# GpSimd's two copies of group 24's sums: an added wait on the last group's differences

## The chip, the cores and the metric

The kernel runs on one core of one Trainium2 chip. The metric is the device time of that core in microseconds (us), the median over several executions; less is better. The core's engines are TensorE (PE, its weight loads PEld), VectorE (DVE), ScalarE (ACT), GpSimd (POOL) and SyncE (SP), which issues DMA transfers. SBUF is the on-chip memory of 128 partitions, PSUM the accumulators' memory.

## The reference, cut to what matters

A graph of 3125 nodes with 32 features and 53125 edges, sorted by their target, goes through two layers. Layer 0 is a tensor-product message pass, layer 1 a graph attention (8 heads) with a small feed-forward network. The change touches layer 1:

```
alpha = leaky_relu(a_src[src] + a_dst[dst])
m     = segment_max(alpha, dst)
ea    = exp(alpha - m[dst])
attn  = ea / segment_sum(ea, dst)
out   = segment_sum(xp[src] * attn, dst)
```

## The kernel before

Each of the 128 partitions holds 416 consecutive edges, which are handled in 26 groups of 16 (g = 0 to 25; `G16` is 26). Since the edges are sorted by target, the segment maximum and the segment sums are running scans along a partition that restart where the target changes. The maximum is kept as it runs, so the sums of a piece are scaled by an exponential of the maximum's growth (the "decays").

For one group of layer 1 the engines do this:

- GpSimd gathers the source rows of the group's 16 edges, one indirect DMA each (L399).
- VectorE, in `exponents(g)`: logits (L730), leaky ReLU (L687), the running maximum `m` by a scan (L738), the maximum before each edge with the penalty of a new segment (L739), and both differences at once (L740), which raises `diffs_ready`.
- ScalarE, in `group_ready(g)`: the values into PSUM (L1041), the exponentials of the differences (L1034), a column of weights (L1072), the carried sums (L1063), the decays in four pieces (L1057). `keep_max(g)` copies the maximum out (L1048) and raises `m_taken`.
- VectorE multiplies values by weights (L749) and scans the sums in four pieces (L760). For the last group both are done piece by piece, in `last_run_sums` (L770, L774).
- ScalarE copies the scanned sums, turned to edge order, into `sums1_by_edge[g % 2]` (L1079, 128x2112 twice a group), and SP stores that buffer to DRAM (L341).

The end differs. The sums of group 24 are copied out not by ScalarE but by GpSimd, in two copies of 128x2112 (L408), after its last gather and a small memset (L402); each raises `late_taken`, for which SP waits before it stores group 24. The last group's sums are copied by ScalarE in four pieces (L1111) and stored in two halves (L345). GpSimd goes on with a memset (L410), waits for all stores, and gathers rows of the sums back: first those of the runs that cross partitions (`end_rows`, L359, waited for by VectorE's L796), then, after a write of merged rows (L416), the 25 gathers for the nodes (L359). The attention output, the feed-forward network and the norms follow, up to the end at 1396.5 us.

Each engine's program runs in the order written; `wait_ge` on a semaphore holds all that stands behind it on that engine. In SBUF, area_a holds `sums1_by_edge`, area_b the sums `z_` that are scanned, area_e the logits, maxima and differences; `banks` is PSUM, with the values and decays.

Of the kernel before, what the change touches and what calls it, by code (L numbers as in the profile page):

```python
# [53 lines left out]
G16 = J // 16  # L54
# [10 lines left out]
def tensor_network(nc, x, src, dst_ext, dst_ends, emb, vec, weight, w1rep, w_units, w_units_e, unit_kinds, sum_k, ident, tri,  # L65
# [13 lines left out]
    with ExitStack() as ctx:  # L79
# [156 lines left out]
        x1_ready, weighed, weights_kept, pen1_ready, diffs_ready, m_carried = sem("x1_ready"), sem("weighed"), sem("weights_kept"), sem("pen1_ready"), sem("diffs_ready"), sem("m_carried")  # L236
# [117 lines left out]
        @block.gpsimd  # L354
        def _(pool):
            pool.memset(zero_tile, 0.0).then_inc(zero_set, 1)

            def gather_row(to, table, index, last_row, semaphore):
                pool.indirect_dma_start(to, None, table, bass.IndirectOffsetOnAxis(ap=index, axis=0),  # L359
                                        bounds_check=last_row, oob_is_err=False).then_inc(semaphore, 16)  # L360

            pool.wait_ge(tables0, 16)
            gather_row(carry_in[:], node_table0, dst_s[:, 0:1], NP - 1, carry0)
            def gather_source(j):
                c = j // TC
                if j % TC == 0 and c >= AHEAD:
                    pool.wait_ge(src_copied, c - AHEAD + 1)
                pool.indirect_dma_start(xs_ring[:, c % AHEAD, j % TC, :], None, node_table0,  # L368
                                        bass.IndirectOffsetOnAxis(ap=src_s[:, j:j + 1], axis=0)).then_inc(src_landed[c % AHEAD], 16)

            pool.wait_ge(consts, CONSTS)
            for j in range(2 * TC):
                gather_source(j)
            pool.wait_ge(bounds_ready, 1)
            pool.wait_ge(zeroed, 16)
            for a in range(A):
                pool.indirect_dma_start(at_starts0, bass.IndirectOffsetOnAxis(ap=start_i[:, a:a + 1], axis=0), grouped[:, a, :],  # L377
                                        None, bounds_check=EP - 1, oob_is_err=False).then_inc(scattered0, 16)
            for j in range(2 * TC, J):
                gather_source(j)  # L380
            pool.wait_ge(zeroed1, 16)
            pool.wait_ge(sums0_out, 16 * G16)
            pool.wait_ge(agg_set, 1)
            for k, part in enumerate(thirds):
                for a in range(part.start, part.stop):
                    gather_row(agg[:, a, :], sums0, end_i[:, a:a + 1], EP - 1, ended0[k])
            for k, part in enumerate(thirds):
                pool.wait_ge(table1_ready, k + 1)
                for a in range(part.start, part.stop):
                    pool.indirect_dma_start(at_starts1, bass.IndirectOffsetOnAxis(ap=start_i[:, a:a + 1], axis=0), dnode[:, a, :],  # L390
                                            None, bounds_check=EP - 1, oob_is_err=False).then_inc(scattered1, 16)
            pool.wait_ge(tables1, 96)
            gather_row(carry_in[:, 0:HEADS], node_table1, dst_s[:, 0:1], NP - 1, carry1)
            for j in range(J):
                g = j // 16
                if j % 16 == 0 and g >= SLOTS:
                    pool.wait_ge(x1_ready, g - SLOTS + 1)
                    pool.wait_ge(diffs_ready, g - SLOTS + 1)
                pool.indirect_dma_start(rows1[:, g % SLOTS, j % 16, :], None, src_table1,  # L399
                                        bass.IndirectOffsetOnAxis(ap=src_s[:, j:j + 1], axis=0)).then_inc(rows1_landed[g % SLOTS], 16)  # L400

            pool.memset(end_rows, 0.0).then_inc(agg_set, 1)  # L402
            late = G16 - 2
            pool.wait_ge(m_taken, late + 1)
            for half in range(2):
                pool.wait_ge(scanned1, 4 * late + 2 * half + 2)
                rows = slice(Z1 // 2 * half, Z1 // 2 * half + Z1 // 2)
                pool.tensor_copy(sums1_by_edge[late % 2][:, :, rows], z_[late % 3].rearrange("p (n j) -> p j n", j=17)[:, 1:17, rows]).then_inc(late_taken, 1)  # L408
            pool.wait_ge(z_taken, 2 * G16 - 4)
            pool.memset(agg1[:, :, Z1:SUM1], -BIG).then_inc(agg_set, 1)  # L410
            pool.wait_ge(agg_set, 3)
            pool.wait_ge(sums1_out[0], 8 * G16)
            pool.wait_ge(sums1_out[1], 8 * G16 + 16)
            gather_row(end_rows, sums1, head_end[:, 0:1], EP - 1, heads_landed)
            pool.wait_ge(merged_ready, 1)
            pool.indirect_dma_start(sums1, bass.IndirectOffsetOnAxis(ap=head_end[:, 0:1], axis=0), merged,  # L416
                                    None, bounds_check=EP - 1, oob_is_err=False).then_inc(merged_out, 16)
            pool.wait_ge(merged_out, 16)
            for k, part in enumerate(thirds):
                for a in range(part.start, part.stop):  # L420
                    gather_row(agg1[:, a, :], sums1, end_i[:, a:a + 1], EP - 1, ended1[k])
# [1041 lines left out]
```

## Time and profile before

| | |
|---|---|
| median of 3 runs | 1399.86 us (1397.52 to 1401.16) |
| the profiled execution, its own time | 1398.31 us |
| its span, first to last instruction | 1396.5 us |
| VectorE busy | 1091.8 us (78%) |
| GpSimd busy | 947.4 us (68%) |
| ScalarE busy | 716.4 us (51%) |
| TensorE busy | 629.2 us (45%) |

The busy time of an engine is that of its instructions, waits left out. The profiled execution is one of its own; its time is the span and about 1.8 us around it.

### The profile page before, as it was taken

What the parts mean: (1) busy time and instruction counts of PE and PEld (TensorE: products, weight loads), DVE (VectorE), ACT (ScalarE), POOL (GpSimd) and SP (SyncE); (2) the same over time, 40 slices, a digit from 0 to 9 for tenths busy, and PEclk for the clock granted to TensorE, in tenths of its full rate; (3) what the DMA queues carried; (4) which work ended last, traced back from release to release, by engine and by line L of the source; (5) the groups of instructions that cost most, each with busy time, mean ns of one, the idle gap of its engine ahead of it and who ended that gap; (6) DMA issues with size and microseconds to landing.
All of it is one profiled execution on the core that took longest, in us unless ns stands there. A gap on an engine that the chain in (4) does not pass through costs nothing.

```text
span 1396.5 us, 13561 instructions
## 1 busy us (share of the span) xinstructions
PE 629.2 (45%) x4173; PEld 274.2 (20%) x4173; DVE 1091.8 (78%) x1218; ACT 716.4 (51%) x1166; POOL 947.4 (68%) x945
## 2 busy tenths in 40 slices
PE   6229999999999999999110000000000000000086
PEld 5213333333333333333000000000000000000085
DVE  9617999999999999999433887777788777779175
ACT  0024555555555565554101577667677666766031
POOL 0777777777777777771577777777777777774340
PEclk9999999999999999999555555555555555555596
DMA  9031111211112112110112144344433433444320
GB/s 295 11 87 25 39 39 40 47 40 39 40 40 47 39 40 43 36 39 20 23 27 63 35 132 147 98 133 148 147 129 102 148 129 102 147 147 152 90 61 12
DMA packets 74609, 111.05 MB, mean 80 GB/s; under 512 B 41761, under 2 KB 61261, under 8 KB 71210
## 3 DMA queue, kind: packets, MB, share of 16 engines
q1 hardware_dynamic: 44154, 88.50, 17.7%
q0 software_dynamic: 30384, 21.69, 9.8%
q8 instruction: 34, 0.56, 0.2%
q14 instruction: 37, 0.30, 0.1%
HBM read 34.78 MB, written 75.45 MB: 79 GB/s over the span
## 4 chain that ended last, share of the span: by engine, by line
POOL 32%; issue 23%; PE 22%; DVE 17%; ACT 3%; DMA 2%; POOLq 0%; DVEq 0%; ACTq 0%; SPq 0%
POOL area_b L399 27%; PE banks L1232 9%; DVE area_b L591 6%; PE banks L1242 4%; PE banks L1212 2%; DVE area_b L570 2%; POOL at_starts L377 2%; PE banks L1190 1%; POOL agg L359 1%; POOL at_starts L390 1%; ACT area_a L916 1%; DVE area_b L572 1%; PE banks L1326 1%; DVE area_a L576 1%; DVE area_a L615 1%
## 5 line engine op out<-in xcount | busy, mean ns | idle before, releaser
L368 POOL DMA_INDIRECT area_a<-node_table,src_s x416 | 433.7, 1043 | 126.8 <-issue 119.5
L399 POOL DMA_INDIRECT area_b<-src_table,src_s x416 | 397.6, 956 | 126.8 <-issue 126.5
L591 DVE TENSOR_TENSOR area_b<-banks,area_b 128x1024 f32<-128x1024 f32 x312 | 370.4, 1215 | 17.6 <-PE banks L1232 14.2
L1232 PE MATMUL banks<-area_b 32*128 32x512 f32 x1248 | 290.7, 652 | 8.4 <-DVE area_b L591 5.5
L1311 PE MATMUL banks<-ident_s,chain_area 128*8 128x128 f32 x1 | 0.4, 377 | 576.8 <-DVE chain_area L785 576.8
L760 DVE TENSOR_TENSOR_SCAN area_b<-banks,area_b 128x1122 f32<-128x1122 f32 x100 | 241.2, 2474 | 0.9
L1079 ACT ACTIVATE area_a<-area_b 128x2112 f32<-128x2112 f32 x48 | 188.2, 3920 | 0.0
L1242 PE MATMUL banks<-area_b 128*32 128x512 f32 x1248 | 167.5, 610 | 0.0
L1057 ACT ACTIVATE banks<-area_e 128x1056 f32<-128x1056 f32 x104 | 107.0, 1045 | 48.7 <-DVE area_b L760 46.4
L936 ACT ACTIVATE area_b<-banks 128x512 f32<-128x512 f32 x104 | 61.5, 591 | 122.8 <-PE banks L1212 122.8
L1232 PEld LDWEIGHTS banks<-area_b 32*128 32x128 f32 x1248 | 94.2, 186 | 140.2 <-issue 50.5
L749 DVE TENSOR_TENSOR area_b<-banks,area_e 128x4096 f32<-128x4096 f32 x25 | 110.6, 4424 | 9.7 <-ACT area_e L1034 9.7
L1220 PE MATMUL banks<-area_b 10*128 10x512 f32 x208 | 117.2, 643 | 0.0
L1311 PEld LDWEIGHTS banks<-ident_s,chain_area 128*8 128x8 f32 x1 | 0.1, 83 | 577.0 <-DVE chain_area L785 577.0
L1212 PE MATMUL banks<-ident_s,area_a 128*128 128x128 f32 x416 | 69.6, 291 | 77.7 <-DVE area_a L576 74.6
L1041 ACT ACTIVATE banks<-area_b 128x512 f32<-128x512 f32 x26 | 26.8, 1031 | 129.8 <-DMA area_b<-src_table,src_s 129.8
L730 DVE TENSOR_TENSOR area_e<-area_b,area_a 128x128 f32<-128x128 f32 x26 | 10.1, 389 | 100.7 <-DMA area_b<-src_table,src_s 100.7
L943 ACT ACTIVATE area_b<-banks 128x512 f32<-128x512 f32 x104 | 61.8, 594 | 37.4 <-PE banks L1220 37.4
L1212 PEld LDWEIGHTS banks<-ident_s,area_a 128*128 128x128 f32 x416 | 44.5, 143 | 165.7 <-issue 94.5
L961 ACT ACTIVATE area_b<-banks 128x192 f32<-128x192 f32 x104 | 28.7, 328 | 91.0 <-PE banks L1253 91.0
L359 POOL DMA_INDIRECT agg<-sums,end_i x25 | 25.3, 1012 | 48.5 <-issue 48.5
L582 DVE TENSOR_TENSOR_SCAN area_a<-area_a 128x544 f32<-128x544 f32 x26 | 33.3, 1280 | 24.9 <-ACT area_a L908 24.9
(235 smaller groups left out, 1082.0 us busy)
## 6 DMA issues: line engine op xcount, KB each, us to landing
sums<-area_a SPq DMA_DIRECT2D x25, 2176.0 KB, 7.0
at_starts<-area_a SPq DMA_DIRECT2D x1, 6656.0 KB, 21.9
area_a<-node_table,src_s POOLq DMA_INDIRECT x416, 2.4
area_a<-at_starts SPq DMA_DIRECT2D x26, 256.0 KB
sums<-area_a SPq DMA_DIRECT2D x26, 256.0 KB, 2.1
area_b<-src_table,src_s POOLq DMA_INDIRECT x416
area_b<-emb SPq DMA_DIRECT2D x104, 20.0 KB
at_starts<-zero_f SPq DMA_DIRECT2D x1, 1664.0 KB, 10.0
```

Source lines behind the costliest of these rows:

```text
L368: pool.indirect_dma_start(xs_ring[:, c % AHEAD, j % TC, :], None, node_table0, bass.IndirectOffsetOnAxis(ap=src_s[:, j:j + 1], axis=0)).th ...
L399: pool.indirect_dma_start(rows1[:, g % SLOTS, j % 16, :], None, src_table1, bass.IndirectOffsetOnAxis(ap=src_s[:, j:j + 1], axis=0)).then_ ...
L591: dve.tensor_tensor(prod[:, c % 4, ORDER[o]], rep[:, n % 2], hid[:, c % 2, :].unsqueeze(1).to_broadcast([P, 2, CE]), ALU.mult).then_inc(pr ...
L749: dve.tensor_tensor(z[g % 3][:, :, 0:C, 1:17], x_by_c[k].unsqueeze(1).to_broadcast([P, HEADS, C, 16]), w[k].unsqueeze(2).to_broadcast([P, ...
L760: dve.tensor_tensor_scan(of, f_[n % 2], of, 0.0, ALU.mult, ALU.add).then_inc(scanned1, 1)
L943: act.activation(hid[:, c % 2, :], hidden_p, ACT.Relu, scale=(2.0 / 10.0 / K) ** 0.5).then_inc(hidden_ready, 1)
L1057: act.activation(f[n % 2][:, :, :, 1:17], dif[g % 2][:, 1, 2 * q:2 * q + 2].unsqueeze(2).to_broadcast([P, 2, C1, 16]), ACT.Exp).then_inc(d ...
L1079: act.activation(sums1_by_edge[k][:, :, rows], z_[g % 3].rearrange("p (n j) -> p j n", j=17)[:, 1:17, rows], ACT.Copy).then_inc(z_taken, 1)
L1212: ins = pe.transpose(turned_x[:, P * t:P * t + P], x_rows[:, c // RING % 2, TC * (c % RING) + t, :], ident_s[:])
L1220: pe.matmul(hidden_p, w1_s, emb_ring[:, c % RING, :], start=True, stop=True).then_inc(hidden_done, 1)
L1232: ins = pe.matmul(rep[:, n % 2, k, :], w_u[rows, slot, :], x_t[rows, c % 2, :], start=True, stop=True)
L1242: ins = pe.matmul(features[C * tile:C * tile + C, :], sumk_s[:, r, :], prod[:, (2 * m + tile // 2) % 4, r, tile % 2, :], start=o == 0, sto ...
```

## The change

GpSimd's two copies of group 24's sums (L408) waited for the scanned sums and for `m_taken` of group 24. Now they also wait until `diffs_ready` has reached 26, that is until VectorE has written the differences of group 25 (L740). Nothing else is changed.

```diff
             pool.memset(end_rows, 0.0).then_inc(agg_set, 1)
             late = G16 - 2
             pool.wait_ge(m_taken, late + 1)
+            pool.wait_ge(diffs_ready, G16)
             for half in range(2):
                 pool.wait_ge(scanned1, 4 * late + 2 * half + 2)
                 rows = slice(Z1 // 2 * half, Z1 // 2 * half + Z1 // 2)
```

## Rows read from the trace of the kernel before

**Rows 1.** The page: busy us (share of the span) xinstructions of each engine.

```profile
PE 629.2 (45%) x4173; PEld 274.2 (20%) x4173; DVE 1091.8 (78%) x1218; ACT 716.4 (51%) x1166; POOL 947.4 (68%) x945
```

**Rows 2.** The chain that ended last, 1264 to 1312 us: start, us, what.

```profile
1268.40 4.11 DVE area_e L738
...
1272.53 3.83 DVE area_e L739
...
1294.96 6.50 DMA sums<-area_a
...
1302.31 2.91 DMA area_e<-sums,head_end
```

**Rows 3.** The timeline, VectorE in group 24: start us, us, engine, line, operation.

```profile
1252.04 0.44 DVE L738 TENSOR_TENSOR_SCAN area_e<-area_e 128x136 f32<-128x136 f32 x1
1252.52 0.29 DVE L739 TENSOR_TENSOR area_e<-area_e 128x128 f32<-128x128 f32 x1
1252.84 0.42 DVE L740 TENSOR_TENSOR area_e<-area_e 128x256 f32<-128x256 f32 x1
```

**Rows 4.** All instances of line 738: duration ns min/median/max, first and last start.

```profile
L738 DVE TENSOR_TENSOR_SCAN area_e<-area_e x26: 440/441/4098, 765.4 to 1268.4; 128x136 f32<-128x136 f32 x26
```

**Rows 5.** The timeline, all engines, after group 24 (in brackets: idle before, its releaser).

```profile
1267.82 0.40 ACT L1048 ACTIVATE area_a<-area_e 128x128 f32<-128x128 f32 x1
1267.95 8.61 SPq L341 DMA_DIRECT2D sums<-area_a  x2
...
1268.13 1.03 ACT L1041 ACTIVATE banks<-area_b 128x512 f32<-128x512 f32 x1
1268.29 7.91 POOL L408 COPY area_a<-area_b 128x2112 f32<-128x2112 f32 x2 [2.63 <-ACT area_a L1048]
1268.40 4.10 DVE L738 TENSOR_TENSOR_SCAN area_e<-area_e 128x136 f32<-128x136 f32 x1
1272.53 3.82 DVE L739 TENSOR_TENSOR area_e<-area_e 128x128 f32<-128x128 f32 x1
...
1276.39 0.42 DVE L740 TENSOR_TENSOR area_e<-area_e 128x256 f32<-128x256 f32 x1
1276.85 0.31 ACT L1034 ACTIVATE area_e<-area_e 128x128 f32<-128x128 f32 x1 [7.69 <-DVE area_e L740]
...
1278.19 1.23 DVE L770 TENSOR_TENSOR area_b<-banks,area_e 128x1024 f32<-128x1024 f32 x1 [1.38 <-ACT area_b L1063]
1279.45 2.49 DVE L774 TENSOR_TENSOR_SCAN area_b<-banks,area_b 128x1122 f32<-128x1122 f32 x1
...
1282.96 0.40 ACT L1048 ACTIVATE area_a<-area_e 128x128 f32<-128x128 f32 x1
...
1288.66 6.67 SPq L345 DMA_DIRECT2D sums<-area_a  x2
...
1292.91 2.02 ACT L1111 ACTIVATE area_a<-area_b 128x1056 f32<-128x1056 f32 x1 [1.62 <-DVE area_b L774]
```

**Rows 6.** Windows: start:end, length, busy PE, PEld, DVE, ACT, POOL, clock, DMA share, GB/s.

```profile
1274.00:1276.00 2.00, 0.00 (x0) 0.00 (x0) 2.00 (x1) 0.00 (x0) 2.00 (x1) 0.50 0.00 0
1276.00:1278.00 2.00, 0.00 (x0) 0.00 (x0) 0.78 (x2) 1.12 (x4) 0.41 (x2) 0.50 0.65 279
1276.00:1284.00 8.00, 0.00 (x0) 0.00 (x0) 6.52 (x6) 5.11 (x8) 0.41 (x2) 0.50 0.66 280
1288.00:1290.00 2.00, 0.00 (x0) 0.00 (x0) 2.00 (x2) 1.36 (x2) 0.00 (x0) 0.50 0.18 55
1288.00:1295.00 7.00, 0.63 (x3) 0.34 (x3) 6.06 (x8) 4.67 (x3) 0.00 (x0) 0.50 0.57 154
...
1295.00:1302.00 7.00, 0.12 (x2) 0.03 (x1) 1.16 (x2) 0.00 (x0) 0.00 (x0) 0.50 0.61 164
```

**Rows 7.** Line 341's stores, 1240 to 1300 us: SP's own time in ns, starts, landing.

```profile
L341 SPq DMA_DIRECT2D sums<-area_a x3: 320/320/320, 1244.1 to 1276.2; - x3
...
DMA to landing us min/median/max: 6.6/7.0/7.2
```

## Prediction, made before the changed kernel was run

> **What bounds the kernel now.** I began with the page's busy shares, to see whether one engine is the bound [rows 1]. No engine is: VectorE (DVE) works 78% of the span and GpSimd (POOL) 68%, and the second half of the kernel waits by turns on gathers and on VectorE. An average over the span says nothing about a wait that is added in the last 130 us, so I went to the chain that ended last, in order of time, for the stretch in which group 24 and group 25 of layer 1 are finished [rows 2]. The reader is to see that the chain there is VectorE's, almost without a gap: the running maximum of group 25 (L738), the max plus penalty (L739), the differences (L740), then through ScalarE's exponentials to the multiplications and running sums of the last group, its last piece copied out by ScalarE (L1111), to the store of the second half of the sums (6.50 us) and GpSimd's gather of the head rows (L359 at 1302.31). Whatever is saved or lost in L738 to L740 moves everything behind it.
>
> Two of these steps look wrong in length: L738 has 4.11 us and L739 3.83 us in the chain. To know what they cost undisturbed I took the same three instructions one group earlier from the timeline [rows 3]: 0.44, 0.29 and 0.42 us, with starts 0.48 and 0.32 us apart. The instances of L738 as a line confirm that this is the rule: 26 of them, median 441 ns, and a single long one of 4098 ns, the last [rows 4]. So group 25 alone is disturbed. The timeline of that stretch says by what [rows 5]: GpSimd's two copies L408 run from 1268.29 for 7.91 us, about 3.95 us each, so the first ends near 1272.24 and the second at 1276.20. L738 starts 0.11 us after the first copy and ends at 1272.50. L739 starts inside the second copy and ends at 1276.35. L740, which starts after both, has its 0.42 us. Each of the two was held until a whole copy was through.
>
> **What the change does, part by part.** It adds one wait on GpSimd, for L740 of group 25. Nothing is removed and no work is added; the two copies and what follows them on GpSimd's queue move.
>
> *What goes.* With no copy running, L738 and L739 take 0.44 and 0.29 us: 4.10 - 0.44 = 3.66 us and 3.82 - 0.29 = 3.53 us, together 7.19 us [rows 3, 5]. L740 then starts at 1269.20 and ends at 1269.62. Is something else ready by then? L740's reader is ScalarE's exponential L1034, 0.04 us after it; ScalarE's last earlier instruction, L1041, starts at 1268.13 and takes 1.03 us, so it is free at 1269.16 [rows 5]. The margin is 0.46 us. The rest of the chain down to the first multiplication of the last group (L770, today at 1278.19) is ScalarE work that starts from L1034, so L770 starts at 1271.00.
>
> *Where the copies go.* They start about 0.07 us after L740, as they now do after ScalarE's L1048 (its end at 1268.22, theirs starts at 1268.29 [rows 5]): from 1269.69 to 1277.60, 1.4 us later than now. Queued behind them on GpSimd is a memset (L410, 0.27 us) and then the gather of the head rows, which waits for the last store, landing at 1294.96 + 6.50 = 1301.46 now [rows 2] and about 1294.3 then; 16 us of cover hide the later memset. The copies' reader is the store of group 24's sums on SP's queue (L341). Behind it in that queue are the two half stores of group 25 (L345), the first at 1288.66 now, 1281.47 then. The store of group 24 is issued at about 1277.65, so the queue order holds nobody.
>
> *Do those stores collide?* Data volumes come from the windows, length by DMA share [rows 6]. The store of group 24, issued at 1276.2 [rows 7], keeps the 16 DMA engines busy for 8 x 0.66 = 5.3 us; its first window's share of 0.65 puts the start of the data at 1276.7, 0.5 us after the issue. The first half store has 7 x 0.57 = 4.0 us of data, from 1289.64 (share 0.18), 1.0 us after its issue at 1288.66 [rows 5, 6]. The second has 7 x 0.61 = 4.3 us. Then: group 24's data from 1278.15 to 1283.45; the first half's may begin at 1282.45, so 1 us overlaps, and all of it is through by 1283.45 + 4.0 = 1287.45. The second half is issued at 1294.96 - 7.19 = 1287.77 and its data begin 1.0 us later. Cost: 0, with 1.3 us to spare; past that, each us comes off the gain.
>
> *One wait that comes nearer.* ScalarE's L1048 for group 25 overwrites a column block of the buffer that the store of group 23 reads; it waits for its landing. Issued at 1267.95 and landing in at most 7.2 us [rows 5, 7], that store is through by 1275.15. L1048 moves from 1282.96 to 1275.77. Margin 0.6 us; a miss would first eat ScalarE's own slack (it idles 1.62 us ahead of its last piece, L1111) [rows 5]. Cost: 0.
>
> *The open price: the copies beside the last group's work.* They now run beside L770 and L774. Not one copy of GpSimd overlaps these in the trace, so I bound it. One end is zero. The other is that of L738 and L739, held for as long as a copy lasts. The input column tells the cases apart: both held instructions read both inputs from area_e, in SBUF, and GpSimd's copy reads SBUF too (area_b); L770 and L774 take one input from banks, that is PSUM, and only one from SBUF [rows 5]. A read path that GpSimd's copy shares with VectorE's second SBUF input would hold L738 and L739 and leave these alone. I take zero: the held pair has a feature that the new neighbours lack. The other end: L770 would begin at 1271.00 in the first copy, be held to 1273.65 and end near 1274.9, L774 would be held to 1277.60 and end at 1280.1, against 1281.94 now. Even then 1.8 us are won.
>
> The Trainium skill, "SBUF — State Buffer", section "Who interferes with whom", says that a VectorE instruction with two SBUF inputs contends with a GpSimd instruction that reads SBUF, and that one with at most one SBUF input, outside the modes that use both ports, does not. The first half agrees with L738's 4.10 us against 0.44; the second no row here shows. By that rule the sum is 7.2 us; against it, 1.8 us.
>
> **The sum.** 7.19 us off 1398.31 us, the profiled execution (span 1396.5), gives 1391.1. The median of the runs shown is 1399.86, that is 1.55 above it, and the runs spread from 1397.52 to 1401.16; on the median the forecast is 1392.7 us, 0.51% less. About 0.3% (4.2 us) is what a measurement of this kernel can tell from no change.
>
> **The rivals.**
> (a) *A copy holds any instruction of VectorE.* Worked out above: 1.8 us won, 1398.0. For it: the only two VectorE instructions issued inside a copy were both held. Against it: both had the same kind of inputs, and only two is not a test.
> (b) *The copies are the ones held.* The same exclusion seen from the other side: from the first L770 on VectorE hardly pauses (0.03 us between L770 and L774), and its last L774, which ends at 1292.9 now, where ScalarE's last piece starts [rows 5], would end at 1285.7. If GpSimd gets a turn only then, the copies end at 1285.7 + 7.9 = 1293.6. From there the three stores need 0.5 + 5.3 + 4.0 + 4.3 us, and 6.50 - 1.0 - 4.3 = 1.2 us from the last data to landing, 15.3 in all, so the last lands at 1308.9 instead of 1301.46: 7.4 us slower, 1407.3. It decides from a definite point: no gain is left once the copies end after 1286.2, that is when they take 16.5 us instead of 7.9; at 20.7 us the kernel is slower by over 0.3%. Against it: in the one case seen the copy started first and VectorE was the one held; here too it would start first, in the 1.4 us in which VectorE waits for ScalarE.
> (c) *The copies are stretched a little*, by half, say: they end at 1281.5, group 24's data at 1287.3, the first half's at 1291.3, and the second half's start 2.6 us late. 4.6 us won, 1395.3.
> (d) *The stall is not the copies'*, so the change doesn't do what it says: the store of group 23 is issued at 1267.95 and might hold VectorE while it reads SBUF. Against it: the DMA engines are idle from 1274 to 1276 (share 0.00) while L739 is still held [rows 6], and 25 other L738 beside such stores and gathers have 0.44 us [rows 4]. Time: unchanged, 1399.9.
>
> **How the numbers follow.** Forecast 0.82; (a) 0.08; (b) 0.04; (c) 0.03; (d) 0.03. Faster is the forecast and (c), 0.85; same is (a) and (d), 0.11; slower is (b), 0.04. The forecast's own time carries the spread of the runs, some 1.8 us to either side, and about 1 us for the margins of 0.5 and 0.6 us above: 1389.5 to 1395.5. Stretched to take in (c) and a shift of the base it is 1389.5 to 1396.5; (a), (b) and (d) lie outside with 0.15.
>
> **What the next profile would show.** L738 and L739 of the last group at 0.44 and 0.29 us; the copies L408 starting within 0.1 us of L740's end, still 3.95 us each; the first L770 and L774 at 1.23 and 2.49 us inside them (held: (a)); the second L341 issued about 8.0 us after L740's end; the last L345 store still 6.5 us to its landing; the head gather L359 at about 1295.1. Longer copies would mean (b) or (c); a long L738 without a copy, (d). I would be wrong above all if one SBUF input is enough for VectorE and GpSimd to exclude each other.

## The result and the profile after

The changed kernel takes 1392.71 us (median of 7 runs, 1390.16 to 1394.15), the kernel before 1399.86 (7 runs, 1397.30 to 1401.16). The ratio is 0.9947 with a 95% interval of 0.9937 to 0.9956: 0.53% faster, 7.2 us. The profiled execution took 1393.45 us, with a span of 1391.6. From the added line on, numbers in the changed kernel are one higher: L738 before is L739 after, L408 is L409.

The timeline of the same stretch answers to [rows 5]: start us, us, engine, line, operation, and in brackets the idle time before.

```profile
1267.18 0.37 DVE L731 TENSOR_TENSOR area_e<-area_b,area_a 128x128 f32<-128x128 f32 x1
1267.34 0.41 ACT L1049 ACTIVATE area_a<-area_e 128x128 f32<-128x128 f32 x1
1267.46 9.94 SPq L341 DMA_DIRECT2D sums<-area_a  x2
...
1267.90 0.44 DVE L739 TENSOR_TENSOR_SCAN area_e<-area_e 128x136 f32<-128x136 f32 x1
1268.38 0.29 DVE L740 TENSOR_TENSOR area_e<-area_e 128x128 f32<-128x128 f32 x1
1268.70 0.42 DVE L741 TENSOR_TENSOR area_e<-area_e 128x256 f32<-128x256 f32 x1
1269.16 0.31 ACT L1035 ACTIVATE area_e<-area_e 128x128 f32<-128x128 f32 x1 [0.50 <-DVE area_e L741]
1269.27 7.78 POOL L409 COPY area_a<-area_b 128x2112 f32<-128x2112 f32 x2 [4.08 <-issue]
...
1270.50 1.23 DVE L771 TENSOR_TENSOR area_b<-banks,area_e 128x1024 f32<-128x1024 f32 x1 [1.37 <-ACT area_b L1064]
1271.76 2.49 DVE L775 TENSOR_TENSOR_SCAN area_b<-banks,area_b 128x1122 f32<-128x1122 f32 x1
1274.17 1.20 DVE L771 TENSOR_TENSOR area_b<-banks,area_e 128x1024 f32<-128x1024 f32 x1
...
1275.28 0.40 ACT L1049 ACTIVATE area_a<-area_e 128x128 f32<-128x128 f32 x1
1275.41 2.49 DVE L775 TENSOR_TENSOR_SCAN area_b<-banks,area_b 128x1122 f32<-128x1122 f32 x1
```

The two long instructions are gone: 0.44 and 0.29 us, where [rows 5] had 4.10 and 3.82. The copies start 0.15 us after L741's end, and beside them L771 and L775 keep 1.23 and 2.49 us. Nothing new is held.

In the kernel before, the first instruction of the same group (L730, now L731) is

```profile
1267.67 0.37 DVE L730 TENSOR_TENSOR area_e<-area_b,area_a 128x128 f32<-128x128 f32 x1
```

The chain that ended last shows the end of this stretch, as [rows 2] did before.

```profile
1285.22 2.03 ACT area_a L1112
1287.27 5.92 DMA sums<-area_a
...
1294.05 2.91 DMA area_e<-sums,head_end
```

The head gather starts at 1294.05 us instead of 1302.31, 8.26 us earlier. Of these, 7.20 us are the two instructions (from L731's start to L741's it is 1.52 us now; before, from 1267.67 to 1276.39, it was 8.72), 0.49 us were already there when the stretch began (L731 at 1267.18 against 1267.67), and 0.58 us came from the last store, which landed 5.92 us after its issue instead of 6.50. But the two spans differ by 4.9 us, not by 8.26. So in these two executions 3.4 us were lost behind the gather. The first row transposes of TensorE (L1326 before, L1327 after) are

```profile
1330.21 0.79 PE L1326 MATMUL banks<-ident_s,area_b 128*128 128x128 f32 x2 [22.13 <-DVE area_a L831]
```

```profile
1321.93 0.79 PE L1327 MATMUL banks<-ident_s,area_b 128*128 128x128 f32 x2 [22.11 <-DVE area_a L832]
```

From there to the end, which is called the tail below, it is 66.3 us before and 69.7 after. The granted clock says why. Windows of the kernel before, then of the changed one; the third number from the right is the clock, as a share of 2.4 GHz.

```profile
1330.00:1332.00 2.00, 1.79 (x8) 1.79 (x9) 2.00 (x3) 0.00 (x0) 1.61 (x2) 0.50 0.39 96
1332.00:1334.00 2.00, 2.00 (x15) 2.00 (x14) 0.41 (x1) 0.35 (x1) 1.39 (x3) 0.73 0.37 113
1334.00:1366.00 32.00, 31.46 (x277) 30.49 (x276) 21.18 (x42) 13.04 (x22) 9.02 (x9) 1.00 0.15 42
```

```profile
1322.00:1326.00 4.00, 4.00 (x19) 4.00 (x20) 2.13 (x2) 0.26 (x1) 3.09 (x4) 0.50 0.38 104
1326.00:1328.00 2.00, 2.00 (x18) 2.00 (x17) 0.62 (x3) 0.34 (x1) 1.70 (x2) 0.85 0.50 128
1328.00:1346.00 18.00, 18.00 (x162) 17.90 (x161) 14.40 (x29) 7.28 (x12) 7.10 (x8) 1.00 0.21 60
1346.00:1354.00 8.00, 7.47 (x35) 6.18 (x34) 4.77 (x8) 3.19 (x5) 0.00 (x0) 0.57 0.00 0
1354.00:1366.00 12.00, 11.42 (x103) 11.18 (x101) 3.89 (x10) 2.82 (x6) 0.00 (x0) 1.00 0.00 0
```

In both, TensorE meets the rows at 1.2 GHz (0.50) after 22.1 us of idle time. In the kernel before it is at 2.4 GHz some 2.9 us later (0.73 is the mean of a window in which it changed) and stays there through 1366; in the changed kernel's execution it needs 4.7 us, and between 1346 and 1354 it is at the lower level for most of the time, though TensorE was idle for 0.5 us only. By the two chains the slower start costs 0.9 us up to the node transposes (L1360, L1361), the fall 3.1 us up to the first norm (L839, L840), and 0.6 us of this come back behind it, together the 3.4 us. Whether this belongs to the change or to the execution is what half of the experiments ask.

### The profile page after: what moved, and what is told of

It is laid out like the page before. It is cut to its first block, busy times and chain, and to the rows that moved or that the text cites. A ratio compares the mean times of both kernels' runs of the same rounds, so it can differ in the third digit from the quotient of the medians.

```text
span 1391.6 us, 13561 instructions
## 1 busy us (share of the span) xinstructions
PE 631.1 (45%) x4173; PEld 277.3 (20%) x4173; DVE 1085.0 (78%) x1218; ACT 716.6 (51%) x1166; POOL 948.1 (68%) x945
## 4 chain that ended last, share of the span: by engine, by line
POOL 33%; issue 23%; PE 22%; DVE 16%; ACT 3%; DMA 2%; POOLq 0%; DVEq 0%; ACTq 0%; SPq 0%
POOL area_b L399 27%; PE banks L1233 9%; DVE area_b L592 6%; PE banks L1243 4%; PE banks L1213 2%; DVE area_b L571 2%; POOL at_starts L377 2%; PE banks L1191 1%; POOL agg L359 1%; POOL at_starts L390 1%; PE banks L1327 1%; ACT area_a L917 1%; DVE area_b L573 1%; PE banks L1328 1%; POOL area_a L368 1%
## 5 line engine op out<-in xcount | busy, mean ns | idle before, releaser
L731 DVE TENSOR_TENSOR area_e<-area_b,area_a 128x128 f32<-128x128 f32 x26 | 10.2, 392 | 101.5 <-DMA area_b<-src_table,src_s 101.5
```

## The experiments: what holds VectorE

**One copy waits, the other doesn't.** The edit, against the kernel before:

```diff
                 pool.wait_ge(scanned1, 4 * late + 2 * half + 2)
+                if half:
+                    pool.wait_ge(diffs_ready, G16)
```

> From the kernel before, with the new wait on the second of GpSimd's two copies only. Theory (a copy holds each VectorE instruction with two SBUF inputs for as long as it lasts): the first copy holds the scan of the maximum, so the last group's scan takes about 4.1 us as before, while the next instruction takes 0.29 us instead of 3.82; the head gather comes 3.5 us earlier than before, and the time falls by 3.5 us (0.25%). Rival (the stall needs both copies, or moves to the next instruction): both still long, no change; or the sum of the two stays 7.2 us.

Timeline, VectorE and GpSimd (L740 to L742 are the scan, the next instruction and the differences):

```profile
1268.98 3.90 POOL L410 COPY area_a<-area_b 128x2112 f32<-128x2112 f32 x1 [2.65 <-ACT area_a L1050]
1269.09 4.11 DVE L740 TENSOR_TENSOR_SCAN area_e<-area_e 128x136 f32<-128x136 f32 x1
1273.23 0.29 DVE L741 TENSOR_TENSOR area_e<-area_e 128x128 f32<-128x128 f32 x1
1273.55 0.42 DVE L742 TENSOR_TENSOR area_e<-area_e 128x256 f32<-128x256 f32 x1
```

One copy holds one instruction, and the other, which starts after L742, holds nothing: half of the change is half of the gain. From the group's first instruction to the head gather it is 31.14 us, 3.50 less than the 34.64 of the kernel before, as expected. The time is 1397.57 us (10 runs) against 1400.65 for the kernel before on the same chip (17 runs), ratio 0.9977 (0.9965 to 0.9988), that is 3.2 us (1.7 to 4.9).

**Memsets in place of the copies**, at the old early time. This kernel leaves out the sums of group 24.

```diff
-                pool.tensor_copy(sums1_by_edge[late % 2][:, :, rows], z_[late % 3]...[:, 1:17, rows])...
+                pool.memset(sums1_by_edge[late % 2][:, :, rows], 0.0).then_inc(late_taken, 1)
```

> From the kernel before, without the new wait, with the two copies replaced by memsets of the same output shape; the sums of group 24 are left out. Theory (the hold is on the SBUF read path that GpSimd shares with VectorE's second SBUF input): a memset reads nothing, so the last group's scan of the maximum takes 0.44 us and the next instruction 0.29 us although the memsets start as early as the copies did. Rival (any GpSimd instruction that uses SBUF holds VectorE): both are held until a memset ends, about 2 us each.

VectorE and GpSimd:

```profile
1267.81 3.66 POOL L408 MEMSET area_a<- 128x2112 f32 x2 [2.62 <-ACT area_a L1048]
1267.92 0.44 DVE L738 TENSOR_TENSOR_SCAN area_e<-area_e 128x136 f32<-128x136 f32 x1
1268.40 0.29 DVE L739 TENSOR_TENSOR area_e<-area_e 128x128 f32<-128x128 f32 x1
```

GpSimd is at work on area_a from 1267.81 to 1271.47 and both instructions of VectorE run inside it undisturbed. From the group's first instruction to the head gather it is 27.44 us, 7.20 less than before: the whole gain, without the new wait. It is GpSimd's reading of SBUF that holds, not its writing. (One execution, 1394.03 us.)

**The last group's values in SBUF.** In the changed kernel, ScalarE puts them there and not in PSUM, so the four multiplications of the last group have two SBUF inputs.

```diff
+        last_x = sb("last_x", [P, CE])
...
-                act.activation(x_by_c[g % 2], rows1[...]
+                to = last_x[:].rearrange(...) if g == G16 - 1 else x_by_c[g % 2]
+                act.activation(to, rows1[...]
...
-   dve.tensor_tensor(z[g % 3][:, heads, 0:C, 1:17], x_by_c[k].unsqueeze(1)...
+   dve.tensor_tensor(z[g % 3][:, heads, 0:C, 1:17], last_x[:].rearrange(...).unsqueeze(1)...
```

> From the changed kernel, with the values of the last group written by ScalarE to SBUF instead of PSUM, so that the last group's four multiplications have two SBUF inputs; the scans keep one. Theory (two SBUF inputs are what is held): the first multiplication starts in the first copy and is held to its end, about 2.9 us instead of 1.23; the second starts in the second copy and is held to its end, 1.2 us or a little more longer than now; the third and fourth keep 1.2 us, all scans 2.49 us. The chain is 2.5 to 3 us later than in the changed kernel. Rival (it is the two tiles in area_e, or that these instructions stand at the start of a copy, and not the count of SBUF inputs): all four multiplications keep 1.2 us.

VectorE and GpSimd:

```profile
1270.14 8.76 POOL L410 COPY area_a<-area_b 128x2112 f32<-128x2112 f32 x2 [4.11 <-issue]
1271.38 3.75 DVE L772 TENSOR_TENSOR area_b<-last_x,area_e 128x1024 f32<-128x1024 f32 x1 [1.38 <-ACT area_b L1066]
1275.16 2.50 DVE L776 TENSOR_TENSOR_SCAN area_b<-banks,area_b 128x1122 f32<-128x1122 f32 x1
1277.57 2.41 DVE L772 TENSOR_TENSOR area_b<-last_x,area_e 128x1024 f32<-128x1024 f32 x1
...
1282.43 1.20 DVE L772 TENSOR_TENSOR area_b<-last_x,area_e 128x1024 f32<-128x1024 f32 x1
```

The same multiplication, of the same size and at the same place, is now held (3.75 and 2.41 us instead of 1.23 and 1.20) while a copy runs, and takes 1.20 when none does; the scan with one input in PSUM keeps 2.50. That settles the open price. Two things came out larger than expected. The first multiplication took 3.75 us and not 2.9: 1.1 us of it lie behind the copy's end (1270.14 + 3.90 = 1274.04), nearly all that it takes when undisturbed (1.20), so next to nothing was done during the copy. And the second copy took longer, too, as all instances of its line show:

```profile
L410 POOL COPY area_a<-area_b x2: 3902/4400/4899, 1270.1 to 1274.0; 128x2112 f32<-128x2112 f32 x2
```

It was held for 1.0 us by the multiplication that had got in before it. So the exclusion works both ways: rival (b) names a real effect, which the changed kernel doesn't meet. (One execution, 1398.17 us. The multiplications' 2.52 and 1.21 us more fall on the chain, 3.7 us together where 2.5 to 3 were expected.)

**Four copies of half the size, without the wait.**

```diff
-            for half in range(2):
-                pool.wait_ge(scanned1, 4 * late + 2 * half + 2)
-                rows = slice(Z1 // 2 * half, Z1 // 2 * half + Z1 // 2)
-                pool.tensor_copy(...).then_inc(late_taken, 1)
+            for q in range(4):
+                pool.wait_ge(scanned1, 4 * late + q + 1)
+                rows = slice(Z1 // 4 * q, Z1 // 4 * q + Z1 // 4)
+                ins = pool.tensor_copy(...)
+                if q % 2:
+                    ins.then_inc(late_taken, 1)
```

> From the kernel before, without the new wait, with the two copies split into four of half the size. Theory (VectorE is held to the end of the copy that runs when it starts, and gets in between two copies): the scan of the maximum, the next instruction and the differences are each held by one copy of about 2 us; together they take some 5.5 to 6 us instead of 8.3, and the head gather comes 2 to 2.5 us earlier than before. Rival (VectorE is held until GpSimd has no copy left): the scan alone takes 8 us, and the sum is as before.

VectorE and GpSimd:

```profile
1268.44 8.25 POOL L408 COPY area_a<-area_b 128x1056 f32<-128x1056 f32 x4 [2.63 <-ACT area_a L1050]
1268.54 2.19 DVE L740 TENSOR_TENSOR_SCAN area_e<-area_e 128x136 f32<-128x136 f32 x1
1270.76 1.91 DVE L741 TENSOR_TENSOR area_e<-area_e 128x128 f32<-128x128 f32 x1
1272.70 2.11 DVE L742 TENSOR_TENSOR area_e<-area_e 128x256 f32<-128x256 f32 x1
```

Three instructions are held, each by one copy of 2.0 to 2.2 us, together 6.2 us instead of 8.3, and VectorE gets in between two copies that follow each other at once. From the group's first instruction to the head gather it is 32.41 us, 2.23 less than before. Here the loss is about the length of a single copy times the instructions that meet one. (One execution, 1396.83 us.)

**Each copy done three times**, in the changed kernel.

```diff
-                pool.tensor_copy(...).then_inc(late_taken, 1)
+                for again in range(3):
+                    if again:
+                        pool.wait_ge(pool_step, 2 * half + again)
+                    ins = pool.tensor_copy(...)
+                    ins.then_inc(late_taken if again == 2 else pool_step, 1)
```

> From the changed kernel, with each of GpSimd's two copies done three times. The breaking point that the prediction worked out is that no gain is left once the copies end after 1286.2 us (about 1285.5 on this kernel's time). Here they end near 1293. Theory (the store of group 24 and the two half stores then follow each other on the DMA engines): the second half lands 15.3 us after the copies' end, near 1308, the time is 7 us over the kernel before (0.5%), 14 to 15 us over the changed kernel. VectorE's multiplications and scans of the last group keep 1.2 and 2.49 us beside all six copies. Rival (the stores overlap more than that, as the half stores are slower for another reason than the DMA engines): the landing at 1302 to 1304, 2 to 3 us over the kernel before.

The time is 1407.45 us (4 runs) against 1400.86, ratio 1.0047 (1.0033 to 1.0062): 6.6 us slower than before. The chain:

```profile
1288.20 3.92 POOL area_a L412
...
1292.98 15.80 DMA sums<-area_a
```

The copies end at 1292.12 and the last store lands at 1308.78, 16.7 us later; the prediction had 15.3. The point where no gain is left is therefore nearer, 1301.46 - 16.7 = 1284.8 instead of 1286.2, still 7.2 us behind the 1277.6 at which the copies were forecast to end. The last group's four multiplications and four scans, each with one input in PSUM, keep 1.20 to 1.23 and 2.49 us beside the copies. This run also shows who else would be held. VectorE in the same stretch:

```profile
1284.27 3.90 DVE L790 COPY chain_area<-area_e 128x8 f32<-128x8 f32 x1
...
1288.64 0.41 DVE L792 TENSOR_TENSOR_SCAN chain_area<-chain_area,banks 8x128 f32<-8x128 f32 x1 [0.47 <-PE banks L1316]
1289.08 3.31 DVE L793 TENSOR_TENSOR_SCAN chain_area<-chain_area 8x128 f32<-8x128 f32 x1
```

The scan L793, both inputs in SBUF, is held; L792 beside it, with one input in PSUM, is not. And the tiny copy L790, 0.14 us without a neighbour (L785 in the kernel before), is held for 3.90 us although it has one input only.

## The experiments: TensorE's clock in the tail

**160 unused matmuls** before TensorE's wait for the rows. They are added work with no use, in a stretch in which TensorE was idle.

```diff
+            for _ in range(160):
+                pe.matmul(banks[:, 7, 0:P], ones_s[:], ident_s[:], start=True, stop=True)
+
             def turn_rows(g):
```

> From the changed kernel, with 160 more matmuls of 128x128 whose result is not used, right before TensorE's wait for the node rows, in a stretch of 22 us in which it did nothing. Theory (the profile of the changed kernel gained 4.9 us and not 8.2 us because TensorE's clock stood at 0.5 for longer after the node rows came): the granted clock is 1.0 when the first row transposes start, they are 0.22 us apart from the start instead of 0.43, and the time is 2 to 4 us under the changed kernel's, 7 to 11 us under the kernel before. Rival (the clock in the tail costs nothing on the path, VectorE or the gathers set it): no change against the changed kernel, or slower where the added matmuls overrun.

My count missed: each of these f32 matmuls is two in the trace, 320 in all, and they last to 1339 us, 15 us past the end of VectorE's work on the rows (1323.5). The time is 1405.72 us (6 runs), ratio 1.0042 (1.0029 to 1.0055). It is of use all the same: with the rows long ready and the clock at 1.0 up to 1376, the tail takes 64.8 us from the first row transposes to the end.

**78 of them**, in the changed kernel and in the kernel before.

> From the changed kernel, with 78 unused matmuls (two passes each, 156 in the trace) before TensorE's wait for the node rows, less than half as many as in the run before, so that they end near 1320 us, ahead of the rows at 1322. Theory (in the changed kernel's profile TensorE's clock at 0.5 cost the tail about 3.3 us more than in the profile before, and the start of the tail costs some 2 us in both): clock 1.0 from the first row transposes, no later dip, 2 to 5 us under the changed kernel, near 1389 us. Rival (the clock comes down again before the rows arrive, or VectorE sets the pace of the tail): within 1 us of the changed kernel, near 1392.5.

> The same added matmuls in the kernel before, without the new wait. Theory: with the clock at 1.0 over the same part of the tail in both, the difference between this run and its partner with the new wait is the 7.2 us of the two held instructions alone, 0.5%; this one lies 2 to 4 us under the kernel before, near 1397. Rival (the added wait won something else besides, in the tail): a difference of 5 us or less, or 9 or more.

The changed kernel with them: 1392.37 us (7 runs, 1389.14 to 1398.45), ratio 0.9953 (0.9934 to 0.9971), no gain over the changed kernel that can be measured. In the profiled execution the added matmuls end 2.4 us ahead of the rows, and the clock is down again when they come: it is 0.79 on average over the next 8 us.

```profile
1322.35 0.80 PE L1330 MATMUL banks<-ident_s,area_b 128*128 128x128 f32 x2 [2.42 <-DVE area_a L832]
```

```profile
1322.00:1330.00 8.00, 7.65 (x55) 7.65 (x56) 3.24 (x6) 0.73 (x2) 5.99 (x6) 0.79 0.41 107
```

The kernel before with them: 1398.21 us (12 runs), ratio 0.9982 (0.9973 to 0.9990). Here the added matmuls end 3.1 us ahead of the rows, longer than in its partner, and yet the clock is still up when they come:

```profile
1329.27 0.49 PE L1329 MATMUL banks<-ident_s,area_b 128*128 128x128 f32 x2 [3.13 <-DVE area_a L831]
```

```profile
1322.00:1330.00 8.00, 4.87 (x44) 4.68 (x43) 5.15 (x10) 0.26 (x1) 6.17 (x7) 1.00 0.40 109
```

So the length of this idle time alone does not tell whether the clock falls. The two medians differ by 5.8 us, between the 7.2 of the theory and the 5 or less of the rival, with a spread of 9 us in one of them. The pair decides nothing.

**88 of them, and two more in the 0.5 us gap** ahead of the first feed-forward matmuls, again in both kernels. The 88 stand where the 78 stood; the rest of the edit is

```diff
                 ins.then_inc(nodes_turned, 1)
+                if k == 0:
+                    for _ in range(2):
+                        pe.matmul(banks[:, 7, 0:P], ones_s[:], ident_s[:], start=True, stop=True)
```

> From the changed kernel, with 88 unused matmuls (176 in the trace) before the wait for the node rows instead of the 78 whose end left TensorE idle for 2.4 us and at clock 0.5 again when the rows came, and two more between the node transposes L1361 and the first feed-forward matmuls L1375, where the changed kernel's TensorE idled 0.5 us and its clock then stood at 0.57 for 8 us. Theory (the tail from the first row transposes to the end takes 66.3 us with the clock up and 69.7 us when it falls once at that gap; 2 us more are lost at its start): the tail takes 64.5 to 66.5 us, the time is 3 to 5 us under the changed kernel, near 1389 us, 0.8% under the kernel before. Rival (the fall of the clock does not come from that gap, or gathers and VectorE take the place of TensorE): the tail still takes 67 to 70 us, the time is within 1 us of the changed kernel.

> The same two additions in the kernel before, without the new wait. It is the partner of the run above: if the clock's course is the same in both, their difference is what the wait alone is worth. Theory: 7.2 us, from the two held instructions; in the profile the tail from the first row transposes to the end is equal in both within 0.5 us. Rival (the wait changes the tail too): tails that differ by over 1 us, and a difference of 5 us or less.

| | median us | runs | lowest, highest | ratio to before (95%) |
|---|---|---|---|---|
| with the new wait | 1389.58 | 5 | 1389.05, 1389.95 | 0.9922 (0.9908 to 0.9936) |
| without it | 1396.88 | 8 | 1396.27, 1398.26 | 0.9972 (0.9961 to 0.9982) |

The kernel before had 1400.97 us here (12 runs). The first 32 us of the tail in steps, with the wait:

```profile
1321.52:1323.52 2.00, 2.00 (x17) 2.00 (x18) 2.00 (x2) 0.00 (x0) 1.70 (x2) 1.00 0.47 115
1323.52:1333.52 10.00, 9.48 (x85) 9.29 (x83) 6.25 (x12) 2.45 (x5) 7.56 (x9) 1.00 0.37 104
1333.52:1353.52 20.00, 19.91 (x174) 18.98 (x173) 15.23 (x32) 10.23 (x16) 2.77 (x3) 1.00 0.09 25
```

The clock is up from the first transposes, 0.9 us after the last of the 88, and stays up over these 32 us; the partner's windows show the same. The tail takes 1387.3 - 1321.52 = 65.8 us with the wait and 1396.5 - 1330.84 = 65.7 us without it: the change does nothing to the tail. And the two medians differ by 7.3 us, what the two held instructions account for. The two profiled executions themselves are 9.2 us apart: 2.05 us were already there when the group's first instruction started (1266.58 and 1268.63), and from there to the start of the differences it is 7.20 us less with the wait, as in the first pair. This is also the fastest kernel of the study, 0.78% under the one before.

In the other profiles of the study the tail from the first row transposes takes 66.3 us (before), 66.7 (quarters), 69.4 to 69.8 (the changed kernel, one copy waiting, memsets, values in SBUF, copies thrice), 67.1 and 67.8 (with 78 matmuls). It doesn't follow the added wait: the kernel with four early copies, without the wait, has the short tail, the one with memsets, equally without it, the long one. So the 3.4 us that the first comparison lacked are not the added wait's. That they belong to the single execution is argued from the repeated runs, of which no trace was kept: each kernel's seven runs fall in two clusters, before 1397.3 to 1397.7 and 1399.9 to 1401.2, after 1390.2 to 1391.2 and 1392.7 to 1394.2; the means of the lower ones differ by 6.7 us, those of the upper ones by 7.2. The clock goes with it: of the 17 executions of the kernel before that were measured beside the run with one waiting copy, the seven shortest (up to 1399.0 us) had a mean granted clock of 0.753 to 0.754, the ten longest (from 1400.5) one of 0.750 to 0.752; in two later samples, of 18 and 12, the two groups overlap in the clock.

What makes the clock fall in one execution and not in another stays open. The 0.5 us gap ahead of the feed-forward matmuls is there in the kernel before, at 1353.6, without a fall; and the last pair of kernels changed the start of the tail and that gap together, so they don't tell which of the two steadied it. A clock that is up at the start was not enough by itself: in the kernel before with 78 matmuls it was up there and fell all the same, to 0.67 in the window from 1354 to 1356 and 0.50 in the next.

## Why the prediction was right, and what it left out

- *What goes*: 7.19 us forecast, 7.20 measured on the chain, 7.3 between two kernels with the same tail. Right, and by the cause given: one copy, one held instruction (second_waits); reading, not writing, on GpSimd's side (memsets); the second SBUF input on VectorE's (values_in_sbuf).
- *The open price*, taken as zero: right. L771 and L775 kept 1.23 and 2.49 us beside the copies, so rival (a) is out; the one test with the other kind of input (values_in_sbuf) was held at once. The rule of the Trainium skill, "SBUF — State Buffer", section "Who interferes with whom", holds here in both halves: two SBUF inputs contend with a reading GpSimd instruction (3.75 against 1.23 us), one doesn't (the same 1.23 and 2.49 us beside the copies as without them). Its proviso, outside the modes that use both ports, fits the 128x8 copy with one input that took 3.90 us instead of 0.14; no run here shows which mode that copy was in.
- *Where the copies go*: forecast to end 1.4 us later than before; they end at 1269.27 + 7.78 = 1277.05, and the store of group 24 is issued at once, 8.0 us after L741's end at 1269.12, as forecast. Each copy takes 3.91 us, 0.04 less than I had read from half of the held pair. In the kernel before they took 3.91 and 4.06: the second one was itself a little longer, as L738 ended only after it had begun.
- *Do the stores collide*: they do overlap, as worked out, and the first half store pays 1 us: its landing takes 7.2 us instead of 6.2. The cover of 1.3 us was enough. The sum for rival (b), 15.3 us for three stores in a row, was 1.4 us too small (16.7 with the copies done three times), so the cover of the whole was 1.4 us thinner than stated.
- *The wait that comes nearer* (L1049): started at 1275.28, directly behind ScalarE's work, not held.
- *The head gather* was forecast near 1295.1 and came at 1294.05: 0.5 us from an earlier start of the group and 0.6 us from the last store, which I had taken to land in 6.5 us and which took 5.9.
- *The sum on the median*, 1392.7 against 1392.71, is closer than its working deserves. The step that missed is the tacit one that everything behind the gather only moves: in the profiled pair it changed by 3.4 us, through TensorE's clock. I had put the spread of the runs on the forecast without asking what it was made of. Both kernels had four of their seven runs in the upper cluster, so the medians came out clean, which is luck in part; with one execution of each, the same change would have read 4.9 us.
- Rivals (b), (c) and (d): the copies were neither held nor stretched, and nothing stalled without them.

## What to carry to other kernels

When a short VectorE instruction takes ten times its usual time, look at what GpSimd runs at that moment: if it reads SBUF and the VectorE instruction has two SBUF inputs, what is seen is a wait for the end of the running copy that is counted as busy time. The cure here was to move the GpSimd work beside VectorE instructions that take an input from PSUM; making it shorter gave back only 2.1 of 7.2 us here. Move it only as far as its reader has slack: here the copies had 7 us, worked out from when the transfers behind them would still fit. And before a gain of half a per cent is read off two profiles, compare the parts that the change can't reach; what these differ by has to come off the comparison first.

## What the runs showed of the hardware

- A held VectorE instruction does next to none of its work during the copy: 3.75 us is 2.66 to the copy's end and 1.1 after it, and undisturbed it takes 1.20. It gets in between two copies that follow each other without a gap, and then holds the second one (4.90 us instead of 3.90).
- GpSimd's memsets of 128x2112 (1.86 us each) did not hold a VectorE scan with two SBUF inputs (0.44 us beside them).
- A 128x8 VectorE copy within SBUF, 0.14 us alone, took 3.90 us beside GpSimd's copies.
- TensorE's clock stood at 1.2 GHz again after 2.4 us of idle time in one profile and still at 2.4 GHz after 3.1 us in another. Kernels that differ only ahead of the tail ran it with or without a later fall, 3.4 us apart. Unused matmuls up to 0.9 and 1.0 us ahead of the first useful one gave 2.4 GHz from the start; the spread of the runs was 0.9 us (5 runs) where the changed kernel had 4.0 (7 runs), and 2.0 us (8 runs) where the kernel before had 3.9 (12 runs).
